# Two routing groups of sixteen tiles instead of four of eight in a mixture-of-experts, convolution, mixture-of-experts block

**Trace summary.** How to read it: one execution, slowest core, us unless ns; L and a number is a source line. 1 busy time by engine, 2 the same in 40 slices (tenths; PEclk the granted TensorE clock), 3 DMA queues, 4 the chain that set the end, 5 groups by cost and what they waited for, 6 DMA issues and landing times.

```text
span 641.9 us, 18605 instructions
## 1 busy us (share of the span) xinstructions
PE 412.1 (64%) x6990; PEld 392.3 (61%) x6990; DVE 368.6 (57%) x1103; ACT 308.1 (48%) x694; POOL 325.2 (51%) x373
## 2 busy tenths in 40 slices
PE   0100284964857956989787168698977806969890
PEld 0100274854855956979676158598966706858890
DVE  5898558796897646213778715621478811523541
ACT  0204554956848817212574345631357603627670
POOL 3537015777777723112336737751222673777662
PEclk9999997897986978778789679687878957979996
DMA  9931907322432299962792175288042112523623
GB/s 298 349 90 50 351 19 277 121 85 69 127 94 68 89 317 379 354 226 93 222 270 71 50 226 152 71 256 299 28 115 75 41 54 76 176 72 91 187 64 117
DMA packets 99487, 99.02 MB, mean 154 GB/s; under 512 B 9286, under 2 KB 90310, under 8 KB 98377
## 3 DMA queue, kind: packets, MB, share of 16 engines
q1 hardware_dynamic: 88578, 77.15, 38.1%
q0 software_dynamic: 9984, 20.60, 9.4%
q10 hardware_dynamic: 840, 0.09, 0.1%
HBM read 62.68 MB, written 35.12 MB: 152 GB/s over the span
## 4 chain that ended last, share of the span: by engine, by line
PE 30%; DVE 29%; POOL 13%; issue 10%; ACT 9%; DMA 8%; SPq 1%; ACTq 0%; POOLq 0%; DVEq 0%
PE bank L1046 27%; POOL slot_x L507 6%; POOL pair_y L515 6%; DVE hl L828 5%; DMA yg<-pair_y 3%; DVE st L718 2%; ACT xn L560 2%; DVE xrows L751 2%; PE bank L1129 2%; ACT hh L613 2%; DMA wgb<-in_L_ffn_Wg_dram 2%; DVE toep L875 2%; DVE wparts L917 1%; ACT xg L570 1%; ACT toep L592 1%
## 5 line engine op out<-in xcount | busy, mean ns | idle before, releaser
L515 POOL DMA_INDIRECT pair_y<-ysb,xs x184 | 179.0, 973 | 229.6 <-ACT ysb L621 200.3
L828 DVE SCALAR_TENSOR_TENSOR hl<-bank,hh 128x512 f16<-128x512 f32 x184 | 126.0, 689 | 156.7 <-ACT hh L613 155.2
L1046 PE MATMUL bank<-xt,w1h 128*128 128x128 f16 x1472 | 160.7, 234 | 38.2 <-ACT xt L607 33.8
L1046 PE MATMUL bank<-w2h,hh 128*128 x736 | 147.9, 233 | 25.6 <-DVE hl L828 15.7
L613 ACT ACTIVATE hh<-bank 128x512 f16<-128x512 f32 x184 | 109.9, 597 | 90.0 <-PE bank L1046 89.3
L1046 PEld LDWEIGHTS bank<-xt,w1h 128*128 x1472 | 122.8, 105 | 48.0 <-ACT xt L607 36.4
L1046 PE MATMUL bank<-xt,w1l 128*128 128x128 f16 x736 | 148.9, 234 | 1.5 <-issue 1.5
L1046 PE MATMUL bank<-w2l,hh 128*128 x736 | 146.9, 233 | 1.5 <-issue 1.5
L1046 PE MATMUL bank<-w2h,hl 128*128 x736 | 147.4, 233 | 0.0
L507 POOL DMA_INDIRECT slot_x<-xrows,slots x128 | 125.2, 978 | 38.5 <-issue 29.3
L621 ACT ACTIVATE ysb<-bank,xs 128x128 f32<-128x128 f32 x184 | 68.0, 370 | 110.5 <-PE bank L1046 90.2
(11 more groups left out here) (159 smaller groups left out, 505.4 us busy)
## 6 DMA issues: line engine op xcount, KB each, us to landing
toep<-kern_d SPq DMA_DIRECT2D x64, 512.0 KB, 7.2
slot_x<-toep SPq DMA_DIRECT2D x8, 1495.0 KB, 6.6
xs<-slot_x SPq DMA_DIRECT2D x88, 130.0 KB
yg<-pair_y SPq DMA_DIRECT2D x32, 256.0 KB
toep<-in_L_ffn_W_dram SPq DMA_DIRECT2D x2, 2048.0 KB, 14.9
pair_y<-ysb,xs POOLq DMA_INDIRECT x184
xa<-in_L_attn_x_dram SPq DMA_DIRECT2D x4, 512.0 KB, 7.4
slot_x<-xrows,slots POOLq DMA_INDIRECT x128
```

Of the source, the lines that this page charges most:

```text
L515: pool.indirect_dma_start(out=pair_y[n // NSB], out_offset=bass.IndirectOffsetOnAxis(ap=target, axis=0), in_=ysb[:, n % YS, :], in_offset= ...
L828: V.scalar_tensor_tensor(hl[:, n % HRING, :], HB[n % HRING][:, :], 0.0, hh[:, n % HRING, :], ALU.max, ALU.subtract).then_inc(s_hl, 1)
L1046: return nc.tensor.matmul(o, lhsT=a, rhs=b, start=start, stop=stop)
```

**Starting point.**

- timed, median of 3: 649.65 us
- the profiled execution, its own time: 643.67 us
- its span: 641.9 us
- PE busy: 412.1 us (64%)
- DVE busy: 368.6 us (57%)
- ACT busy: 308.1 us (48%)
- POOL busy: 325.2 us (51%)
- mean granted TensorE clock: 0.864
- POOL L515, scatter of a block's outputs: 184 of 973 ns
- POOL L507, scatter of a tile's rows: 128 of 978 ns
- toep<-kern_d, Toeplitz loads: 64 of 512 KB

**Reference program.**

```python
x = x + 0.5 * ffn(layernorm(x), W1, b1, W2, b2, Wg, bg)
x = x + attn(layernorm(x), log_dt, B, C, D)
x = x + 0.5 * ffn(layernorm(x), W1, b1, W2, b2, Wg, bg)

def ffn(x, W1, b1, W2, b2, Wg, bg):          # 8 experts, hidden 512, top 2
    gate_scores = softmax(einsum('btc,ce->bte', x, Wg) + bg)
    h = relu(einsum('btc,ech->bteh', x, W1) + b1)
    expert_out = einsum('bteh,ehc->btec', h, W2) + b2
    topk_scores, topk_idx = top_k(gate_scores, 2)
    sel = take_along_axis(expert_out, topk_idx[..., None], axis=2)
    return sum(sel * softmax(topk_scores)[..., None], axis=2)

def attn(x, log_dt, B, C, D):                # 64 states per channel
    dtA = exp(log_dt)[:, None] * (-0.5 * arange(1, 65))[None, :]
    B_bar = expm1(dtA) / A * B
    kernel = einsum('dn,dnk->dk', C * B_bar, exp(dtA[:, :, None] * arange(256)))
    return causal_convolution(x, kernel) + D * x      # by FFT in the reference
```

**Patch.** G goes from 4 to 2, so a group has sixteen tiles and NSB = (16*128*2 - 8)//128 + 8 = 39 blocks, 156 in all. The blocks run in three stretches: layer one's two groups together, then each group of layer two by itself. No stretch begins its first products before the one before it has ended, and pieces for a group of layer two whose place lies behind the end of the stretch ahead of it are held there (`held`) and done between the stretches. The second group of layer one is routed from place -4, its rows scattered from 13.6. The convolution takes one group of sixteen tiles where it took two of eight. The first group's high parts are made by a maximum of two equal operands instead of a copy. Constants that follow from G, and the buffers' sizes, change with it.

```diff
-G = 4
+G = 2
...
-for m in range(0, G, 2):
-    NORMS += [("conv", m), ("conv", m + 1), ("router", G + m), ("router", G + m + 1)]
+for m in range(G):
+    NORMS += [("conv", m), ("router", G + m)]
...
-STEP = [-2, -1]
-for _n in range(BLOCKS):
-    if len(STEP) < NQ * PAIRS and first_block(len(STEP)) <= _n + AHEAD + 2:
-        STEP.append(_n)
+STRETCHES = [(0, G * NSB)] + [(q * NSB, (q + 1) * NSB) for q in range(G, NQ)]
+
+
+STEP = []
+for _a, _z in STRETCHES:
+    _pairs = [np for np in range(NQ * PAIRS) if _a <= first_block(np) < _z]
+    STEP += [_a - 2, _a - 1]
+    _next = 2
+    for _n in range(_a, _z):
+        if _next < len(_pairs) and first_block(_pairs[_next]) <= _n + AHEAD + 2:
+            STEP.append(_n)
+            _next += 1
 PAIR_AT = {n: np for np, n in enumerate(STEP)}
+
+
+def held(at, q):
+
+    last = (q - G + 2) * NSB - 1
+    return at if q < G or at <= last else last + (at - last) / 500
+
+
+def held_all(q, pieces):
+    for at in pieces:
+        yield held(at, q)
...
-TWO_BY_TWO = [0, 0.5, TO_ACT + 0.2, TO_ACT + 0.7]
+TWO_BY_TWO = [(TO_ACT + 0.2) * (u // 2) + 0.5 * (u % 2) for u in range(UNITS)]
 
 
 def router_places(start):
-    at = {"stat": start, "xn": start + 1 + DVE_TO_ACT}
+    at = {"stat": start, "xn": start + 0.5 * QUADS + DVE_TO_ACT}
     at["split"] = at["xn"] + ACT_TO_DVE
     at["logit"] = at["split"] + 0.1
-    at["route"] = at["logit"] + 2 * (TO_ACT + 0.1) + TO_DVE
+    at["route"] = at["logit"] + QUADS * (TO_ACT + 0.1) + TO_DVE
...
+MID = [conv_places((m + 1) * NSB + 6) for m in range(G)]
+CONV = [MID[m]["end"] for m in range(G)]
+ROUTE = [router_places(at) for at in (-80, -4)]
+ROUTE[1]["scatter"] -= 2
...
-    ROUTE += [router_places(end), router_places(end + 6.4)]
-for at in (ROUTE[5], ROUTE[7]):
-    at["scatter"] += 5
+    ROUTE.append(router_places(at + TCHUNKS * CONV_STEP + TO_DVE + 0.1))
...
-POWERS = {"at": 6, "step": 1.2}
+POWERS = {"at": 4, "step": 1.1}
...
             side = Side(rows_side())
-            for n in range(BLOCKS):
-                scatter_outputs(n)
-                side.upto(n + 3)
+            side.upto(-0.1)
+            for a, z in STRETCHES:
+                for n in range(a, z):
+                    scatter_outputs(n)
+                    side.upto(min(n + 3, z - 1) if n < z - 1 else z - 0.01)
...
-            copy_rows(0)
-            copy_rows(1)
-            for n in range(BLOCKS + AHEAD):
-                if n < BLOCKS:
-                    relu(n)
-                if n >= AHEAD:
-                    output(n - AHEAD)
-                    if n - AHEAD in PAIR_AT:
-                        copy_rows(PAIR_AT[n - AHEAD])
-                side.upto(n - 2)
+            for a, z in STRETCHES:
+                copy_rows(PAIR_AT[a - 2])
+                copy_rows(PAIR_AT[a - 1])
+                for n in range(a, z + AHEAD):
+                    if n < z:
+                        relu(n)
+                    if n >= a + AHEAD:
+                        output(n - AHEAD)
+                        if n - AHEAD in PAIR_AT and n - AHEAD < z - 2:
+                            copy_rows(PAIR_AT[n - AHEAD])
+                    side.upto(n - 2 if n < z + AHEAD - 1 else z - 0.01)
...
-                link(V.tensor_copy(high, src))
+                if norm == 0:
+                    link(V.tensor_tensor(high, src, src, ALU.max))
+                else:
+                    link(V.tensor_copy(high, src))
...
+            for part in range(QUADS):
+                statistics(0, part, True)
             gate_weights()
-            statistics(0, 0, True)
-            statistics(0, 1)
             for _ in deviations(0):
                 pass
             for u in range(UNITS):
                 split(0, u)
-            statistics(1, 0, True)
-            statistics(1, 1)
+            weight_maxima(0)
             for _ in route(0, ROUTE[0]):
                 pass
-            for i in range(4):
+            for i in range(1, 4):
                 weight_maxima(i)
+            for part in range(QUADS):
+                statistics(1, part, True)
+            weight_scales()
             for _ in deviations(1):
                 pass
-            weight_scales()
...
+            for a, z in STRETCHES:
+                for n in range(a, z):
+                    expert_hidden(n)
+                    side.upto(n - 1, 2)
+                side.upto(z - 0.01)
...
-            transpose_rows(0)
-            transpose_rows(1)
-            for n in range(AHEAD):
-                hidden(n)
-            for n in range(BLOCKS):
-                if n + AHEAD < BLOCKS:
-                    hidden(n + AHEAD)
-                if n >= YRING:
-                    pe.wait_ge(s_ya, n - YRING + 1)
-                if n in PAIR_AT:
-                    transpose_rows(PAIR_AT[n])
-                if n - YRING in PAIR_AT:
-                    pe.wait_ge(s_xtc, PAIR_AT[n - YRING] + 1)
-                output(n)
-                side.upto(n)
+            for a, z in STRETCHES:
+                if a:
+                    pe.wait_ge(s_ya, a)
+                transpose_rows(PAIR_AT[a - 2])
+                transpose_rows(PAIR_AT[a - 1])
+                for n in range(a, a + AHEAD):
+                    hidden(n)
+                for n in range(a, z):
+                    if n + AHEAD < z:
+                        hidden(n + AHEAD)
+                    if n >= YRING:
+                        pe.wait_ge(s_ya, n - YRING + 1)
+                    if n in PAIR_AT and n < z - 2:
+                        transpose_rows(PAIR_AT[n])
+                    if n - YRING in PAIR_AT:
+                        pe.wait_ge(s_xtc, PAIR_AT[n - YRING] + 1)
+                    output(n)
+                    side.upto(n if n < z - 1 else z - 0.01)
```

More of the change, by code:

```diff
@@ L121, in conv_places @@
 def conv_places(comb):
-    at = {"comb": comb, "xn": comb + 2 + DVE_TO_ACT}
+    at = {"comb": comb, "xn": comb + QUADS + DVE_TO_ACT}
     at["split"] = at["xn"] + ACT_TO_DVE
@@ L130 @@
 CONV_STEP = 0.2
-MID = [conv_places(at) for at in (32, 50, 82, 96)]
-CONV = [MID[2 * m + 1]["end"] for m in range(G // 2)]
-ROUTE = [router_places(at) for at in (-20, -8, 5, 18)]
+MID = [conv_places((m + 1) * NSB + 6) for m in range(G)]
+CONV = [MID[m]["end"] for m in range(G)]
+ROUTE = [router_places(at) for at in (-80, -4)]
+ROUTE[1]["scatter"] -= 2
 for at in CONV:
-    end = at + TCHUNKS * CONV_STEP + TO_DVE + 0.1
-    ROUTE += [router_places(end), router_places(end + 6.4)]
-for at in (ROUTE[5], ROUTE[7]):
-    at["scatter"] += 5
+    ROUTE.append(router_places(at + TCHUNKS * CONV_STEP + TO_DVE + 0.1))
 LAST = [{"comb": (G + m + 1) * NSB + 4} for m in range(G)]
 RATES = 3
-POWERS = {"at": 6, "step": 1.2}
+POWERS = {"at": 4, "step": 1.1}
 KERNEL = POWERS["at"] + KCHUNKS * POWERS["step"] + 2
@@ L169, in macaron_kernel @@
         xparts = [r[:, :, 0:D].bitcast(F16) for r in xrow]
-        xpair = [xrows[:, 2 * m * TG:2 * (m + 1) * TG, 0:D].bitcast(F16).rearrange("p t (s c) -> p t s c", s=2) for m in range(G // 2)]
         xhl = [r.rearrange("p t (s c) -> p t s c", s=2) for r in xparts]
-        etab = sb("etab", [1, NQ, 4], I32)
+        etab = sb("etab", [1, NQ, WORDS], I32)
         w1h, w1l, w2h, w2l = ([sb(f"{n}{k}", [P, E * P], F16) for k in range(HC)] for n in ("w1h", "w1l", "w2h", "w2l"))
@@ L184, in macaron_kernel @@
         xn = sb("xn", [P, XN, D])
-        cvt = sb("cvt", [P, 2, 2 * TG, CB])
+        cvt = sb("cvt", [P, 2, TG, CB])
         tail = sb("tail", [P, 2, TOP_K, TG, 2], I32)
@@ L265, in macaron_kernel @@
         xb = [YB[n % YRING][:, D:D + 2 * P].bitcast(F16).rearrange("p (a s t) -> p a s t", a=2, s=2) for n in range(YRING)]
-        s_x = sems("s_x", G)
+        s_x = sems("s_x", 4)
         s_w1, s_w1b, s_b1, s_w2, s_b2, s_wg, s_s4 = (sem(n) for n in ("s_w1", "s_w1b", "s_b1", "s_w2", "s_b2", "s_wg", "s_s4"))
@@ L343, in _, with load_x @@
         def _(sp):
-            def load_x(g):
-                sp.dma_start(xa[:, g * TG:(g + 1) * TG, :], x_t[:, g * TG:(g + 1) * TG, :]).then_inc(s_x[g], 16)
+            def load_x(i):
+                part = slice(i * NT // 4, (i + 1) * NT // 4)
+                sp.dma_start(xa[:, part, :], x_t[:, part, :]).then_inc(s_x[i], 16)
             def fill(q):
@@ L397, in kernel_side @@
                     load_toeplitz(c)
-                for c in range(TRING, G // 2 * TCHUNKS):
+                for c in range(TRING, G * TCHUNKS):
                     m, i = divmod(c - TRING, TCHUNKS)
@@ L426, in _ @@
                          w1[:, D - 1:D, :].rearrange("e a h -> a e h").to_broadcast([P, E, HID])).then_inc(s_w1b, 16)
-            sp.wait_ge(s_pad, 1)
-            fill(0)
             sp.dma_start(w2st.rearrange("p (j c) -> p j c", c=D),
@@ L432, in _ @@
             sp.dma_start(w1st[CH:P, :], b1.rearrange("(a e) h -> a (e h)", a=1)).then_inc(s_b1, 16)
-            fill(1)
+            sp.wait_ge(s_pad, 1)
+            fill(0)
             load_x(2)
             load_x(3)
+            fill(1)
```

(99 more changed lines are left out.)

**After the run.** Run time went up by 6.5%.

The changed kernel takes 690.05 us, the median of four runs (689.22 to 696.04), where the kernel before took 649.71 us in its own four: a ratio of 1.0651, 95% interval 1.0593 to 1.0709. It is slower by 38 to 46 us. The profiled execution was the slowest of the four (696.04 us, span 693.9 us), and that of the kernel before was faster than its median (643.67 us, span 641.9 us), so the stages of the two profiles lie 52 us apart, not 40.

A forecast was written before the change was run, and what follows sets the result against it. TensorE bounds undisturbed blocks (2.80 us for two), waits between engines where side work intervenes. 89 + 235 + 61 + 112 + 61 + 62 + 19 = 639 us profiled, 645 us timed, between 622 and 670, against 649.65 us.

The forecast's parts named there:

- the end: After the last blocks: four quads to gather instead of two, 19 us instead of 14.
- layer two's groups would be routed and scattered with TensorE idle, 61 us each: Layer two: 41 us of scatters, some 13 us of logits and routing, 6.7 us to the first matmul, twice.
- the blocks with the convolution: Layer two, between the idle stretches: 39 blocks 57 us, convolution 33 us, combining and splitting about 22 us; 112 us.
- the last group: Layer two's last 39 blocks: 57 us and about 5 us at the low clock, 62 us in the sum.
- the first block would come at 89 us: Start: 89 us instead of 82.6; the 8.65 us cast goes, but 32 row scatters precede the block, not 16.
- the 41 us foretold: Start: 32 row scatters, 1.26 us apart, ahead of the first block where 16 were: 41 us.
- the 6.7 us taken from the kernel before: Time from the last scatter's issue to the first matmul of its group, used for layer two's idle stretches.
- layer one would take about 235 us: Layer one: 14 blocks less at 2 to 3 us and half as many short routing operations, from 278.5 us.
- the old stage: Layer one in the kernel before: 278.5 us, with TensorE busy 204 us and VectorE 186 us.
- the slower side: Layer one keeps 74 us of idle TensorE, takes 250 us, kernel about 662 us; slower by over 0.5%: chance 0.39.

**Why the prediction was wrong.**

It foretold 645 us and a likelier gain than loss; the kernel took 690.05 us, above the range of 622 to 670 us. The stages of the forecast add up to 639 us and those of the profile to 694 us: 20 us too few at the start, 19 in layer one, 11 in layer two and 5 at the end.

- **Main cause.** The row scatters that a group needs before its first block doubled, from 16 to 32, and in layer two they, the logits and the routing stood open with TensorE idle. A group's 32 row scatters are issued one by one by GpSimd, 1.27 us apart, and the program reads no row of the group before the last has landed. Each group of layer two is routed and scattered in a stretch of its own, so its 41 us of scatters ran beside no block. TensorE stood still for 49.5 us and 49.7 us inside stretches of 63.4 and 62.0 us, where the kernel before had two waits of 41.4 us together. In layer two TensorE's idle time rose by 67 us and its busy time fell by 27 us, so that layer took 40 us longer. The first product came 26 us later, the end took 10 us more, and layer one's blocks 24 us less: 52 us in the two profiles, 40 us by the medians.

- **How much of that is the scatters.** With half of layer two's row scatters left out the changed kernel took 649.1 us (41 us less), with half of layer one's 653.0 us (37 us less, in one run). But the kernel before, with the same half of layer two's left out, took 617.8 us (29 us less): most of their cost was there before the change. For this half the change raised it by some 9 to 12 us; at the same rate all of layer two's scatters would make 18 to 24 us of that layer's 40, an estimate from these runs. The rest in layer two is read from the stages and was not taken apart: about 21 to 22 us of each idle stretch are logits, routing, and the first rows' load and transposes, none of it under blocks either. For layer one no such run of the kernel before was made.

- **That layer two's groups would be routed and scattered with TensorE idle, 61 us each, right.** 63.4 and 62.0 us were measured. But the blocks with the convolution took 120.6 us where 112 us were foretold, a miss of 9 us whose term was not found; the last group took 61.0 us where 62 us were.

- **That the first block would come at 89 us, wrong: 108.7 us.** This is the largest miss, 20 us. The forecast works back to a first scatter at about 41 us; it went out at 56.9 us. Of these 15.6 us, 8.7 us are a stall that was taken to be gone. In the kernel before, a copy had stood 8.65 us behind a subtraction of GpSimd, and a maximum of two equal operands put in its place was reckoned free of that; in fact the stall came back, 8.67 us on the last deviation in one execution and 8.90 us on a maximum in another. The Trainium skill, "SBUF — State Buffer", section "SBUF: two separate sides", says that a VectorE operation with two SBUF inputs and a GpSimd operation that reads SBUF lock each other out for a whole instruction, as one in VectorE's two-port mode is locked out too; the traces agree, with 0.42 us becoming 8.90 us. Some 4.6 us more are that execution's own: with the gate weights there by 15.0 us, two others had the first scatter at 52.3 us and the first product at 105.1 us. The last 2 us are the longer chain of sixteen tiles. Behind the first scatter, the scatters took the 41 us foretold and 0.7 us more, and from the last one's issue to the first product it was 10.1 us, not the 6.7 us taken from the kernel before. Putting the fill of the slots ahead of the second weights' load again changed nothing (690.28 us).

- **That layer one would take about 235 us, wrong: 254 us.** The sum took 43 us off the old stage for fourteen blocks and short routing operations, which takes TensorE's idle time to shrink with the blocks. What fell was TensorE's busy time, by 23 us; its idle time stayed at 74 us. The sum did not ask what GpSimd does there. Between 155 and 218 us it issues two row scatters and one output scatter for every block, 3.9 us a block; in the 67 us from 155 us on it is busy 51 us and TensorE 34. The second group's first block then waited for its rows (us in total, times, longest):

```profile
PE bank L1156 <- DMA xs<-slot_x: 8.2, 1, 8.2
```

With half of layer one's scatters left out that stage lost 26 us, so this step failed by a missing term: scatters at 1.27 us beside blocks that TensorE does in 1.4 us. The old stage had them too, 59 row scatters in 278 us.

- **That the slower side would be layer one keeping its idle time, 662 us, partly right.** Layer one kept 74 us of TensorE's idle time (255.7 less 181.4 us), as that sentence has it, and its 250 us came near the 254 us measured, but the start, the end and layer two's 11 us were missing in it. The end took 24 us where 19 us were foretold, 10 us more than before: four quads go through two buffers, and the last load, of 3.95 us, is only issued when an earlier quad is combined, 8 us behind the load before it.

- **The clock is not the cause.** It was granted at the lower level, 1.2 GHz (0.50), where TensorE did nothing in the idle stretches, and the first 48 matmuls after one, not quite two blocks, took 4.9 to 5.3 us where 50 take 2.8 later on, some 2.2 to 2.6 us lost each time; but the last group had 0.97 of the full clock and 61.0 us for its 39 blocks.

What stays open: the change made the groups larger and also kept each stretch's first products, and the routing of the next group, behind the end of the stretch before. No run has the one without the other, so how much of the 125 us belongs to the group size and how much to that order is not shown. Open too is how much the idle stretches would cost if the second group's combination and norms of layer one were done in the first of them, where VectorE is busy 9.3 of 63.4 us. This was not tried either.

**What to carry to other kernels.**

When padding is traded for group size, price the serial work that a group must finish before its first block, and ask which other group's blocks run meanwhile: four groups left 41 us of such waits in layer two, two groups left 99 us, and the 58 us between them are more than the 27 us of TensorE's time that fourteen blocks fewer saved. Give each engine its own sum per block in each stage: two row scatters and one output scatter are 3.9 us of GpSimd against 1.4 us of matmuls. Where an operation was replaced to keep clear of a lock between two engines, look for what next stands in the same window.

**What the runs showed of the hardware that was not expected.**

- A row scatter of 128 rows mostly takes 1.26 to 1.27 us, 0.96 us and 0.30 us before the next, in idle stretches as beside blocks. Three of the first group's took 1.7 to 2.0 us, and two of these started within 0.1 us of an operation of VectorE's that made the weights' low parts (74.97 and 74.87 us) or bias (84.69 and 84.60 us).
- Small operations of VectorE stood behind GpSimd's subtraction (8.81 us, 8.84 us in the kernel before), a different one from one execution to the next: a scalar-tensor-tensor of 16 columns (8.67 us), a maximum of 256 columns (8.90 us), a subtraction of 256 columns (8.91 and 8.93 us), a copy of 256 columns in the kernel before (8.65 us).
- The small gate weights, loaded beside large loads in another queue, were taken up at 15.0, 17.0 and 19.5 us in three executions with the same order of loads at the start. VectorE was busy until 15.0 us in the first, so the landing differed by 4.5 us at least.
